# Graph attention: three of every 104 row gathers issued row by row from SyncE and ScalarE

### Which function is being tuned?

```python
h = relu(layernorm(x)) @ W_node.T                # per node, 4 heads x 32
e = edge_attr @ W_edge.T
att = leaky_relu(sum(concat(h[src], h[tgt], e) * a, -1), 0.2)
m = maximum(segment_max(att, tgt), 0)
ex = exp(att - m[tgt])
denom = segment_sum(ex, tgt) + (num_edges - deg) * exp(-m)
out = x + segment_sum(ex / denom[tgt] * h[src], tgt)
```

### What was edited?

Blocks 2, 5 and 8 (that is block 0 of the next lap) of every eight get only 12 of their 13 steps from GpSimd. The 128 rows of the 13th step are fetched by 128 DMAs of one row (544 bytes) each, in part by SyncE and in part by ScalarE. The 384 row DMAs of a lap are spread over the eight blocks: SyncE issues 220 and ScalarE 164. The row numbers come as a new input `single` through a small SBUF tile, from which each engine loads them into registers, 16 at a time. VectorE waits for all rows of its block too. The last lap is peeled from the hardware loop.

```diff
+SINGLES = (2, 5, 8)
+SINGLE_JOBS = {7: [(0, 0, 16, 12), (2, 104, 14, 10)], 0: [(0, 28, 30, 22)], 1: [(0, 80, 27, 21)], 2: [(1, 0, 25, 19)], 3: [(1, 44, 25, 19)], 4: [(1, 88, 23, 17)], 5: [(2, 0, 30, 22)], 6: [(2, 52, 30, 22)]}
...
+        def pool_steps(i):
+            return KB - 1 if by_single(i) else KB
...
+        def single_rows(eng, m, p0, n, done):
+            slot = SINGLES[m] % SLOTS
+            for a in range(p0, p0 + n, 16):
+                b = min(a + 16, p0 + n)
+                _, at = nc.values_load_multi_w_load_instructions(
+                    sidx[0:1, m, a:b], engines=(eng.engine,), min_val=0, max_val=NP - 1,
+                    skip_runtime_bounds_check_because="node numbers of the input")
+                for j in range(b - a):
+                    eng.dma_start(slots[a + j:a + j + 1, slot * KB + KB - 1, :], rows[ds(at[j], 1), :]).then_inc(done, 16)
...
@@ SyncE, body(it, q), behind the store
+                for m, p0, n, _ in SINGLE_JOBS.get(q, ()):
+                    if not late(it, m, q):
+                        lap = single_lap(it, m, q)
+                        sp.wait_ge(sidx_dma[m], lap * 16 + 16)
+                        after(sp, val_done, lap * UN + SINGLES[m] - SLOTS + 1)
+                        sp.sem_inc(single_turn, 1)
+                        single_rows(sp, m, p0, n, row_dma[q, m, "sp"])
...
@@ GpSimd, body(it, q)
-                for j in range(KB):
+                i = it * UN + q
+                for j in range(pool_steps(i if isinstance(i, int) else UN + q)):
...
@@ ScalarE, body(it, q), behind copy_state(i - 1, ...)
+                for m, p0, n_sp, n in SINGLE_JOBS.get(q, ()):
+                    if not late(it, m, q):
+                        lap = single_lap(it, m, q)
+                        act.wait_ge(sidx_dma[m], lap * 16 + 16)
+                        after(act, val_done, lap * UN + SINGLES[m] - SLOTS + 1)
+                        act.sem_inc(single_turn, 1)
+                        single_rows(act, m, p0 + n_sp, n, row_dma[q, m, "act"])
...
@@ VectorE, logits(it, q)
-                dve.wait_ge(gather_dma[s], it * (32 * KB) + 16 * KB * (q // SLOTS + 1))
+                dve.wait_ge(gather_dma[s], gathered(it, q))
+                if by_single(i if isinstance(i, int) else UN + q):
+                    for k, jobs in SINGLE_JOBS.items():
+                        for m, _, n_sp, n_act in jobs:
+                            if SINGLES[m] % UN == q:
+                                lap = it if SINGLES[m] < UN else it - 1
+                                dve.wait_ge(row_dma[k, m, "sp"], lap * (16 * n_sp) + 16 * n_sp)
+                                dve.wait_ge(row_dma[k, m, "act"], lap * (16 * n_act) + 16 * n_act)
```

More of the change, by code:

```diff
@@ L32, with graph_attention_kernel @@
 RING = 8
+SINGLES = (2, 5, 8)
+SINGLE_JOBS = {7: [(0, 0, 16, 12), (2, 104, 14, 10)], 0: [(0, 28, 30, 22)], 1: [(0, 80, 27, 21)], 2: [(1, 0, 25, 19)], 3: [(1, 44, 25, 19)], 4: [(1, 88, 23, 17)], 5: [(2, 0, 30, 22)], 6: [(2, 52, 30, 22)]}
 PIECES = 8
 PT = T // PIECES
-def graph_attention_kernel(nc, x, x_t, src, dstf, dst16, lasts, ends, first, ea, w_node, w_node_t, a_blk, we2,
+def graph_attention_kernel(nc, x, x_t, src, dstf, dst16, lasts, ends, first, single, ea, w_node, w_node_t, a_blk, we2,
                            ident_c, centre_c, cols_c, out):
@@ L65, in graph_attention_kernel @@
         idx = sb("idx", [P, 2, SLOTS * KB], i32)
+        sidx = sb("sidx", [1, len(SINGLES), P], i32)
         slots = sb("slots", [P, SLOTS * KB, ROW], fp32)
@@ L157, in graph_attention_kernel @@
         gather_dma = [sem(f"gather_dma{k}") for k in range(SLOTS)]
+        sidx_dma = [sem(f"sidx_dma{k}") for k in range(len(SINGLES))]
+        row_dma = {(k, m, e): sem(f"row_dma_{e}{k}_{m}") for k, jobs in SINGLE_JOBS.items() for m, _, _, _ in jobs
+                   for e in ("sp", "act")}
+        sidx_taken, single_turn = sem("sidx_taken"), sem("single_turn")
         store_dma = [sem(f"store_dma{k}") for k in range(2)]
@@ L174, in after, with by_single, gathered, late @@
                 eng.wait_ge(s, v)
+        def by_single(i):
+            return (i % UN in SINGLES or (i and i + UN in [a + i - i % UN for a in SINGLES])) and i > 0
+        def pool_steps(i):
+            return KB - 1 if by_single(i) else KB
+        def gathered(it, q):
+            s = q % SLOTS
+            lap = sum(pool_steps(UN + b) for b in range(UN) if b % SLOTS == s)
+            done = sum(pool_steps(b) for b in range(q + 1) if b % SLOTS == s)
+            if isinstance(it, int) and it == 0:
+                return 16 * done
+            one = sum(pool_steps(UN + b) for b in range(q + 1) if b % SLOTS == s)
+            zero = sum(pool_steps(b) for b in range(UN) if b % SLOTS == s)
+            return it * (16 * lap) + 16 * (zero + one - lap)
+        def single_rows(eng, m, p0, n, done):
[7 more added lines that the diff above has]
+                    eng.dma_start(slots[a + j:a + j + 1, slot * KB + KB - 1, :], rows[ds(at[j], 1), :]).then_inc(done, 16)
+        def late(it, m, q):
+            return isinstance(it, int) and (it + (1 if SINGLES[m] <= q else 0)) * UN + SINGLES[m] >= EB
+        def single_lap(it, m, q):
+            return it + (1 if SINGLES[m] <= q else 0)
         def loop(eng, body):
@@ L178, in loop @@
                 body(0, q)
-            with eng.Fori(1, ITERS) as it:
+            with eng.Fori(1, ITERS - 1) as it:
                 for q in range(UN):
                     body(it, q)
+            for q in range(UN):
+                body(ITERS - 1, q)
         EB = ITERS * UN
@@ L237, in _ @@
             sp.dma_start(idx[:, 0, :], src[:, 0:SLOTS * KB]).then_inc(idx_dma[0], 16)
+            for m in range(len(SINGLES)):
+                sp.dma_start(sidx[:, m, :], single[:, m * P:(m + 1) * P]).then_inc(sidx_dma[m], 16)
             sp.wait_ge(filled, 1)
@@ L255, in _ @@
                 sp.dma_start(big[:, a:b], td_rows[:, a:b]).then_inc(td_dma[k], 16)
+            for k in range(2):
+                sp.wait_ge(rows_stored[k], 16 * (STEPS // 2))
+            for m in range(len(SINGLES)):
+                sp.wait_ge(sidx_dma[m], 16)
+            sp.sem_inc(single_turn, 1)
+            for q in range(UN):
+                for m, p0, n, _ in SINGLE_JOBS.get(q, ()):
+                    if SINGLES[m] <= q:
+                        single_rows(sp, m, p0, n, row_dma[q, m, "sp"])
             state_rows = state_d[0:P * T, :].rearrange("(p t) r -> p (t r)", p=P)
@@ L266, in body @@
                     j = it * 2 + q // SLOTS
-                    after(sp, gather_dma[SLOTS - 1], j * (16 * KB))
+                    if q:
+                        sp.wait_ge(gather_dma[SLOTS - 1], gathered(it, SLOTS - 1))
+                    elif not (isinstance(it, int) and it == 0):
+                        sp.wait_ge(gather_dma[SLOTS - 1], gathered(it - 1, UN - 1))
                     sp.dma_start(idx[:, 1 - q // SLOTS, :], src[:, ds(j * (SLOTS * KB) + SLOTS * KB, SLOTS * KB)]).then_inc(idx_dma[1 - q // SLOTS], 16)
@@ L274, in body @@
                     store(i - 1, 1 - q % 2)
+                for m, p0, n, _ in SINGLE_JOBS.get(q, ()):
+                    if not late(it, m, q):
+                        lap = single_lap(it, m, q)
+                        sp.wait_ge(sidx_dma[m], lap * 16 + 16)
+                        after(sp, val_done, lap * UN + SINGLES[m] - SLOTS + 1)
+                        sp.sem_inc(single_turn, 1)
+                        single_rows(sp, m, p0, n, row_dma[q, m, "sp"])
+                for m, a in enumerate(SINGLES):
+                    if q == a % UN:
+                        lap = it + 1 if a < UN else it
+                        if not (isinstance(it, int) and (lap * UN + a >= EB or lap == 0)):
+                            after(sp, sidx_taken, lap * len(SINGLES) - len(SINGLES) + m + 1)
+                            sp.dma_start(sidx[:, m, :], single[:, ds(lap * (len(SINGLES) * P) + m * P, P)]).then_inc(sidx_dma[m], 16)
             loop(sp, body)
@@ L407, in body @@
                     copy_state(i - 1, 1 - v, it, q)
+                for m, p0, n_sp, n in SINGLE_JOBS.get(q, ()):
[5 more added lines that the diff above has]
+                        single_rows(act, m, p0 + n_sp, n, row_dma[q, m, "act"])
+                        if p0 + n_sp + n == P:
+                            act.sem_inc(sidx_taken, 1)
             def copy_state(b, k, it, q):
@@ L414, in copy_state @@
                 nc.scalar.copy(R[:, k, :, :], vcols(k)[:, :, 1:COL].rearrange("p c t -> p t c")).then_inc(copied, 1)
+            for k in range(2):
+                act.wait_ge(rows_stored[k], 16 * (STEPS // 2))
+            for m in range(len(SINGLES)):
+                act.wait_ge(sidx_dma[m], 16)
+            act.sem_inc(single_turn, 1)
+            for q in range(UN):
+                for m, p0, n_sp, n in SINGLE_JOBS.get(q, ()):
+                    if SINGLES[m] <= q:
```

(16 more changed lines are left out.)

### Where does the old version spend its time?

How to read it: one execution, slowest core, us unless ns; L and a number is a source line. 1 busy time by engine, 2 the same in 40 slices (tenths; PEclk the granted TensorE clock), 3 DMA queues, 4 the chain that set the end, 5 groups by cost and what they waited for, 6 DMA issues and landing times.

```text
span 5178.0 us, 21393 instructions
## 1 busy us (share of the span) xinstructions
PE 811.9 (16%) x3685; PEld 829.3 (16%) x3685; DVE 2436.2 (47%) x3235; ACT 1373.1 (27%) x1012; POOL 3341.5 (65%) x3530
## 2 busy tenths in 40 slices
PE   5321111111111111111111111111111111111100
PEld 3221111111111111111111111111111111111100
DVE  6326444445544444554444455444445544444553
ACT  7012222223222222322222232222223222222320
POOL 6576666667666666766666676666667666666746
PEclk6555555555555555555555555555555555555555
DMA  7233433344433334443433444343344434334443
GB/s 249 76 116 116 121 118 109 116 119 135 123 112 119 109 115 120 135 122 110 120 109 116 119 135 122 110 120 111 116 119 135 122 110 120 109 116 119 135 138 109
DMA packets 189542, 627.98 MB, mean 121 GB/s; under 512 B 74865, under 2 KB 75634, under 8 KB 188882
## 3 DMA queue, kind: packets, MB, share of 16 engines
q0 software_dynamic: 115936, 252.37, 21.2%
q1 hardware_dynamic: 73586, 375.40, 19.3%
HBM read 382.66 MB, written 244.86 MB: 121 GB/s over the span
## 4 chain that ended last, share of the span: by engine, by line
another core or an unknown queue 27%; issue 25%; DVE 24%; DVEq 11%; ACT 10%; POOL 3%; PE 0%; DMA 0%; ACTq 0%; POOLq 0%; SPq 0%
DVE V L584 12%; DVEq L560 9%; ACT R L414 8%; DVE V L594 6%; POOL slots L293 3%; ACT pen L359 1%; DVE V L570 1%; DVE D L573 1%; DVE D L577 1%; DVEq L592 1%; DVEq L576 1%; DVE att L567 0%; DVE z L563 0%; DVE att L575 0%
## 5 line engine op out<-in xcount | busy, mean ns | idle before, releaser
L293 POOL DMA_INDIRECT slots<-rows_scratch,idx x3224 | 3051.4, 946 | 1629.3 <-issue 971.0
L745 PEld LDWEIGHTS ae<-w_att,eab 128*128 128x128 f32 x3224 | 735.0, 324 | 3922.7 <-issue 3307.5
L745 PE MATMUL ae<-w_att,eab 128*128 128x8 f32 x3224 | 684.3, 329 | 3973.2 <-issue 1789.8
L594 DVE TENSOR_TENSOR_SCAN V<-A,V 128x1848 f32<-128x1848 f32 x248 | 993.6, 4006 | 18.2
L403 ACT ACTIVATE A<-D 128x1848 f32<-128x1848 f32 x248 | 425.2, 1714 | 1847.1 <-DVE V L594 953.5
L414 ACT COPY R<-V 128x1768 f32<-128x1768 f32 x248 | 792.5, 3195 | 2.7 <-DVE V L594 2.7
L563 DVE TENSOR_TENSOR z<-z,ae 128x52 f32<-128x52 f32 x248 | 51.6, 208 | 1502.8 <-remote 1271.8
L570 DVE TENSOR_TENSOR_SCAN V<-pen,att 128x56 f32<-128x56 f32 (+1 forms) x248 | 68.3, 275 | 805.8 <-ACT R L414 502.3
L584 DVE TENSOR_TENSOR V<-slots,wexp 128x1716 f32<-128x1716 f32 x124 | 400.7, 3232 | 13.8
L584 DVE TENSOR_TENSOR V<-slots,extra 128x1716 f32<-128x1716 f32 x124 | 400.5, 3230 | 13.8
L401 ACT ACTIVATE wexp<-D 128x52 f32<-128x52 f32 x124 | 27.0, 218 | 1428.3 <-DVEq L579 1180.9
(11 more groups left out here) (155 smaller groups left out, 577.4 us busy)
## 6 DMA issues: line engine op xcount, KB each, us to landing
state_scratch<-R SPq DMA_DIRECT2D x248, 884.0 KB
eab<-in_ea_dram SPq DMA_DIRECT2D x126, 832.0 KB
slots<-rows_scratch,idx POOLq DMA_INDIRECT x3224
rows_scratch<-slots SPq DMA_DIRECT2D x14, 476.0 KB
tdst_scratch<-eab SPq DMA_DIRECT2D x4, 1612.0 KB
big<-tdst_scratch SPq DMA_DIRECT2D x8, 806.0 KB
big<-in_x_t_dram SPq DMA_DIRECT2D x14, 448.0 KB, 6.5
big<-in_x_dram SPq DMA_DIRECT2D x7, 896.0 KB, 8.2
```

Of the source, the lines that this page charges most:

```text
L293: pool.indirect_dma_start(buf, None, table, bass.IndirectOffsetOnAxis(ap=index, axis=0)).then_inc(done, 16)
L594: nc.vector.tensor_tensor_scan(V[:, k, 0:VAL * COL], a_all, V[:, k, 0:VAL * COL], 0.0, ALU.mult, ALU.add).then_inc(scanned, 1)
L745: last = mm(ps_ae[k][:, n * 2 * H:(n + 1) * 2 * H], eab[:, k, n * P:(n + 1) * P], w_att[:, :], start=True, stop=True)
```

### How long did it take before?

| | before |
|---|---|
| time, median of 3 | 5160.07 us |
| profiled execution: time, span | 5179.78 us, 5178.0 us |
| VectorE busy | 2436.2 us (47%) |
| ScalarE busy | 1373.1 us (27%) |
| GpSimd busy | 3341.5 us (65%) |
| TensorE busy | 811.9 us (16%) |
| mean share of the 16 DMA engines, data rate | about 0.4, 121 GB/s |

### What was predicted before the run?

The loop was taken as bounded by the circle of VectorE and ScalarE plus a late TensorE; late rows add 27 us a lap, 850 us over 31 laps: 5160 + 850 = 6010, predicted 6000 us, 8 in 10 between 5350 and 7900.

### Faster or slower?

The edit cost 68.7% of the run time.

The changed kernel takes 8717.57 us (median of 10 runs, 8707.62 to 8725.31) for 5160.73 us before: ratio 1.687, 95% interval 1.685 to 1.690. That is 3557 us more, where 840 us more were forecast, and it is above the top of the range, 7900 us.

What follows compares the result with a forecast made beforehand.

Steps and rivals of the forecast that it cites:

- The price of a row: Row DMA issue: 0.4 us a row, from SyncE's store at 0.33 us plus register work; 17 to 22 rows about 8 us.
- several slow instructions to each row: SyncE's register instructions, 0.70 us each in places: issue itself would set the lap, far above 8000 us; no separate chance given.
- The late rows: Blocks 2, 5 and 8: VectorE waits for rows behind ScalarE's copy, 8 us plus some 3 us, 11 us each.
- ScalarE's 7.36 us: ScalarE's free time in the other blocks, which about 8 us of row issue was said to about fill.
- half a wait of 11 us: One of three late-row waits may hide in TensorE's stall, so two and a half were counted: 27 us a lap.
- Three gathers count nothing: Main loop: GpSimd does not bound it, so three gathers fewer a lap only lengthen its wait; counted as nothing.
- the strongest one to the other side: Issuing nearly free, TensorE's stall easing as gathers thin out: 116 us gained, 5044 us; faster by over 0.2% had 0.11.
- The direction of the whole, slower: Whole kernel: slower by over 0.2%, chance 0.85.

Runs made afterwards that it cites:

- fixed addresses: Changed kernel without the register loads of row numbers, each row DMA reading a fixed table row, one instruction a row for three: 7130.33 us (one run).

### Why was the prediction wrong?

**The main cause.** The issue of the row DMAs, one by one on SyncE and ScalarE, sets the lap: VectorE waited 3893 us for rows (25 us before), and SyncE's queue is half of the chain that ended last. With the row DMAs left out, GpSimd still relieved, the kernel took 5073 us, and the whole slowdown was gone. Two things make the issue long. Running gathers slow it nearly fivefold, on SyncE 2.13 us from one row to the next for 0.45 us: with all row DMAs kept and one gather a block in place of 12 or 13, the kernel took 6271 us, 2446 us less than 8717 us. And three instructions a row, 220 rows a lap on SyncE, and the register loads are too much even undisturbed: the same 6271 us are 1110 us more than before. Set against the kernel before with equally few gathers (3971 us), where the stall behind TensorE is gone too, the undisturbed rows cost 2300 us and the slowing adds 1257 us. So the slowing is worth between 1257 and 2446 us of the 3557 us. The larger figure is the likelier: from row to row beside gathers SyncE lost 74 us a lap by its records, of the 79 us by which the two laps with rows differ.

**The price of a row: the first step that failed.** The prediction put a row at 0.4 us, from SyncE's store with register work. That is right where no gather runs (0.44 us with the gathers thinned out) and wrong by a factor of five beside gathers, which run for about half of the time after the change. It is the larger part of the miss: with the gathers thinned out the time was 6271 us, 271 us above the forecast. That this is near is luck, as the steps below show. The sign stood in the trace of before, in SyncE's register instructions at 0.70 us and others of the same engine and kind at 0.04 us (ns, min/median/max):

```profile
L261 SPq FUSED_REGOPS  x234: 37/43/729, 603.9 to 4997.4; - x117
```

The prediction named this case, several slow instructions to each row and far above 8000 us, and put it outside its range. Asked what else was running then, the trace answers: between 700 and 4900 us of before, of SyncE's register operations, moves and DMAs 45% of 1173 took 0.65 us or more where a gather began in the last 1.3 us, none of 84 elsewhere.

**The register loads: a term left out.** Loading the row numbers takes 1.6 us (SyncE) and 2.4 us (ScalarE) in the median of all loads, two to most bundles; 11% of the chain after is SyncE's. With the gathers thinned out they still took 34 us of SyncE's lap of 187 us. The Trainium skill, Runtime: NRT & Kernel Launch, Instruction fetch mechanics, puts a register load at about 200 ns a register, for loads from HBM. By that 16 registers would take 3.2 us, an estimate; here 16 registers from SBUF took 2.7 us on SyncE and 3.6 us on ScalarE (medians), to either side of that. The gathers did not lengthen them: 2.7 and 3.6 us with the gathers thinned out as well.

**The late rows: right place, wrong size.** It was foreseen that blocks 2, 5 and 8 would wait for rows that ScalarE issues behind its copy. They did, but 3893 us over 92 blocks is 42 us each, not 11 us, and still 29 us with the gathers thinned out and a row at 0.44 us. The prediction priced the last bundle of ScalarE alone. But SyncE issues its share for each such block in three bundles, some 73 rows (32 us at 0.44 us) and a third of its loads (11 us), about 43 us in all, and the first of them stands behind a state store that waits for ScalarE's copy: once such a block has begun, SyncE pauses 14.5 us. That makes 58 us before the next such block can begin, stores and landing not counted, where VectorE and ScalarE need 13.8 us a block, 41 us for three. The rows of the other blocks were put to fit into ScalarE's 7.36 us. Beside gathers they did not, and VectorE's wait for the copy rose by 1137 us; with the gathers thinned out they did, and it was 732 us for 806 us before.

**What was gained back.** The stall behind TensorE, 1503 us in all, disappeared in the longer lap (27 us). The prediction took off half a wait of 11 us for it, 5.5 us a lap; 48 us a lap came back. That is the luck in 6271 us: there 85 us a lap of waiting for rows, where three waits of 11 us were forecast, stand against 47 us of this stall that are gone.

**Three gathers count nothing: wrong by a little.** Left alone, the relief of GpSimd was worth 67 us, 1.4% (interval 0.9 to 2.0%). VectorE hardly waited for a gather, and yet the gathers held the loop up through TensorE: with one gather a block left in place of 13, the kernel before took 3971 us, and VectorE's wait for TensorE fell from 1503 to 80 us. The prediction named this way as the strongest one to the other side, at 5044 us. The direction of the whole, slower, was right.

**Not the cause: fetching a longer program.** The instruction packets rose from 15 to 437, 13 or 14 a lap, which looks guilty. With the gathers thinned out and 435 packets still fetched, the slow instructions were gone. The Trainium skill, Runtime: NRT & Kernel Launch, Instruction fetch mechanics, has it that an engine fetches its next block of instructions on its own while it runs the current one, the cost "mostly hidden". This run agrees, but for one place: behind the branch that closes the loop SyncE stands still for 2.5 us once a lap, 1.3% of the 187 us.

**Open.** The three runs with fewer gathers or fixed addresses were taken once each; the differences read from them are 1100 us and more, where runs of one kernel differ by about 1%. By what way gathers slow the other sequencers (the descriptors that GpSimd writes, or the packets of its queue) was not separated. Fewer gathers also mean fewer bytes, 437 MB for 632 MB in the kernels with row DMAs. In the kernel before, TensorE's last recorded matmul of the slow pair starts at 2518.0 us and VectorE goes on only at 2525.7 us; the 7.7 us are not explained.

### What carries over to other kernels?

An engine with idle time is not a free place for DMAs: count the instructions of its sequencer, three to a row here and the register loads beside, and take their price from a stretch where the same neighbours are at work, not from the best record. A small part of the rows in such a stretch can take most of the loss: 21% of SyncE's steps from row to row fell beside gathers, and they took more than half of its row time. One indirect DMA of 128 rows cost GpSimd 1.25 us; the same 128 rows issued singly cost two engines together some 56 us of issue at 0.44 us each, and about 2 us each beside gathers. And an engine that nobody waits for may still set the pace through what it does to others: taking it away, with the data left stale, shows it in one run.

### What did the hardware show?

- While GpSimd's gathers run, sequencer instructions of SyncE and ScalarE often take 0.70 us each (29 to 225 ns otherwise), with gaps of about another 0.7 us, register moves as well as DMAs. It lasts some 4 us beyond the last gather: that one starts at 4023.4 us and the rows are fast again from 4028.4 us.
- Register loads are not slowed: 16 registers took 2.7 us on SyncE with all the gathers and with hardly any.
- TensorE has such gaps too in a row of many instructions, one recorded matmul in about 2.8 us; the wait of VectorE behind it, 1503 us, fell to 80 us with one gather a block. No such records were seen on VectorE.
- ScalarE starts its bundles fast even beside gathers: at 4001 us it issued eight rows in 4 us, before it fell to one in 2 to 4 us. SyncE does not, though it had just paused some 15 us ahead of its store: from 4005 us on its steps take 1.4 to 3.6 us from the first. Why is open.
- The branch that closes the loop costs SyncE 2.4 us and ScalarE 4.0 us of standstill (2.5 and 2.4 us with the gathers thinned out) once the program fetches 13 or 14 instruction packets a lap; in the kernel before, with 15 packets in all, it was 0.7 us on SyncE.
